# Result scatters to rows of their own, target rows worked out on GpSimd, and two steps moved in GpSimd's order

## The edit

Empty places of tile j now have rows of their own behind the 4097 rows of results (4097 + 128 j + place), so no two scatters write one row, and a scatter no longer waits for the one before it. VectorE's two operations that work out the target rows, for each of the two parts of the list, go; GpSimd does them with eight, each waiting for the one before: for the first part after gather 3, for the second after gather 12 and scatter 6. At the second part of the list gathers 11 and 12 are issued one after the other, and scatter 6 after both; before, scatter 6 stood between them. The two splits of the second recurrence's weights into high and low halves move from after scatters 0 and 2 to after scatters 12 and 14.

```diff
-    y_dram = nc.dram_tensor("y_rows", (2 * NTOK + 1, D), F32, kind="Internal").ap()
+    y_dram = nc.dram_tensor("y_rows", (2 * NTOK + 1 + STILES * P, D), F32, kind="Internal").ap()
...
+            iota(spare_row[:, :], [[P, STILES]], 2 * NTOK + 1, 1)
...
+            def targets(first, end):
+                of = slice(first, end)
+                then_wait(pool.tensor_scalar(target[:, of], signed_row[:, of], 0.0, None, ALU.is_equal))
+                then_wait(pool.tensor_tensor(target[:, of], target[:, of], spare_row[:, of], ALU.mult))
+                then_wait(pool.tensor_tensor(target[:, of], target[:, of], signed_row[:, of], ALU.add))
+                then_wait(pool.tensor_scalar(size[:, of], signed_row[:, of], -2.0, float(NTOK), ALU.mult, ALU.add))
+                then_wait(pool.tensor_scalar(signed_row[:, of], signed_row[:, of], 0.0, None, ALU.is_lt))
+                then_wait(pool.tensor_tensor(size[:, of], size[:, of], signed_row[:, of], ALU.mult))
+                then_wait(pool.tensor_tensor(target[:, of], target[:, of], size[:, of], ALU.add))
+                then_wait(pool.tensor_copy(row_of_y[:, of], target[:, of]))
+
             def scatter_y(j):
-                pool.wait_ge(s_target, 1 if j < FIRST else 2)
                 pool.wait_ge(y_out, j + 1)
-                if j >= 1:
-                    pool.wait_ge(y_st[(j - 1) % 4], 16 * ((j - 1) // 4 + 1))
...
             for j in range(FIRST):
                 gather_h(j, j if j < 4 else j % 2, EARLY * P)
+                if j == 3:
+                    targets(0, FIRST)
                 if j >= 5:
                     scatter_y(j - 5)
-                if j in (5, 7):
-                    split_rec((j - 1) // 2)
...
             for j in range(FIRST, STILES):
                 gather_h(j, j % 2)
-                scatter_y(j - 5)
+                if j == FIRST + 1:
+                    scatter_y(j - 6)
+                    targets(FIRST, STILES)
+                if j > FIRST:
+                    scatter_y(j - 5)
+                if j in (17, 19):
+                    split_rec((j - 13) // 2)
...
                         if (k, s) == (15, 2):
                             keep_early()
-                            rows_of_results(0)
...
-            def rows_of_results(c):
-                tiles = (slice(0, FIRST), slice(FIRST, STILES))[c]
-                link(ve.tensor_scalar(of_second[:, tiles], of_second[:, tiles], 0.0, float(NTOK), ALU.is_lt, ALU.mult))
-                ve.tensor_tensor(row_of_y[:, tiles], of_second[:, tiles], row_of_slot[:, tiles], ALU.add).then_inc(s_target, 1)
...
             expert_tile(8, 0)
-            rows_of_results(1)
```

More of the change, by code:

```diff
@@ L145, in adaln_ffn @@
         row_of_y = sb("row_of_y", [P, STILES], I32)
-        of_second = sb("of_second", [P, STILES])
+        signed_row = sb("signed_row", [P, STILES])
+        spare_row = sb("spare_row", [P, STILES])
+        target = sb("target", [P, STILES])
+        size = sb("size", [P, STILES])
         root = sb("root", [P, 2, TILES])
@@ L284, in adaln_ffn @@
         s_empty = sem("s_empty")
-        s_target = sem("s_target")
         s_tanh = sem("s_tanh")
@@ L1512, in list_rows @@
                 signed = bank[b][:, 196:196 + n]
-                link(ve.tensor_copy(of_second[:, tiles], signed))
-                ve.scalar_tensor_tensor(row_of_slot[:, tiles], of_second[:, tiles], -1.0, of_second[:, tiles],
+                link(ve.tensor_copy(signed_row[:, tiles], signed))
+                ve.scalar_tensor_tensor(row_of_slot[:, tiles], signed_row[:, tiles], -1.0, signed_row[:, tiles],
                                         ALU.mult, ALU.max).then_inc(s_route, 1)
-            def rows_of_results(c):
-                tiles = (slice(0, FIRST), slice(FIRST, STILES))[c]
-                link(ve.tensor_scalar(of_second[:, tiles], of_second[:, tiles], 0.0, float(NTOK), ALU.is_lt, ALU.mult))
-                ve.tensor_tensor(row_of_y[:, tiles], of_second[:, tiles], row_of_slot[:, tiles], ALU.add).then_inc(s_target, 1)
             def list_words(c):
```

## What the kernel has to compute

```python
h = scan(lambda h, z: tanh(h * leak + sigmoid(h @ Wh.T + z @ Wz.T + b) * z))          # 64 steps
gate_hidden = einsum('nh,erh->ner', h, W_A)
topk_scores, topk_idx = top_k(sqrt(sum(gate_hidden ** 2)), 2)                          # 2 of 8 experts
y = einsum('nef,ehf->neh', silu(einsum('ner,efr->nef', gate_hidden, W_B)) * einsum('nh,efh->nef', h, W_up), W_down)
x = x + einsum('neh,ne->nh', y, softmax weights of the two)
h2 = scan(lambda h, x: tanh(x @ Wx + b + h @ Wh))                                      # 64 steps
out = x + bitlinear(gelu(bitlinear(h2, w1)), w2)
```

## The kernel as it stood

| what | value |
| --- | --- |
| time, median of 3 (lowest to highest) | 382.89 us (380.89 to 383.64) |
| profiled execution: its time / its span | 377.31 us / 375.6 us |
| busy: TensorE (PE), VectorE (DVE), ScalarE (ACT), GpSimd (POOL) | 321.8, 251.5, 230.6, 192.9 us |
| chain that ended last: share of `y_rows<-z_lo,row_of_y` DMAs | 9.7% |
| 39 scatters L555 on POOL: one / idle before them | 991 ns / 62.2 us |
| POOL iota of 128x16 f32 (`token_id`), mean of 2 | 144 ns |
| POOL L528, 4 operations that each wait for the one before: idle before them | 0.2 us |
| result copy L673 of tile 33: starts, lasts; scatter of tile 33 starts | 263.61, 0.38; 264.86 us |
| PE busy in 175.50:200.00, 200.00:250.00 and 250.00:270.00 | 24.50, 50.00, 20.00 us |

### One profiled run, no edit

The page is one execution under the profiler, slowest core; times in us unless marked ns, Lnnn a source line. Parts: engine busy times, 40 slices in busy tenths (PEclk is TensorE's granted clock), DMA queues, the critical chain, the costliest instruction groups (busy, mean ns, idle before and its releaser), DMA issues.

```text
span 375.6 us, 11755 instructions
## 1 busy us (share of the span) xinstructions
PE 321.8 (86%) x3815; PEld 225.8 (60%) x3816; DVE 251.5 (67%) x836; ACT 230.6 (61%) x692; POOL 192.9 (51%) x186
## 2 busy tenths in 40 slices
PE   2587777777776899999999999999997899999983
PEld 2344454444453466665777777777776678888852
DVE  5556766758898669576546662444344999999774
ACT  2356666665556755454555555555554889989982
POOL 5649999999793356435465554545231122212230
PEclk9999999997699899999999999999999999999999
DMA  8993174581114387774545544544212213220001
GB/s 217 200 400 128 44 265 132 218 301 52 42 44 138 117 269 245 239 245 127 156 127 152 167 154 126 166 142 151 75 58 86 79 49 117 72 82 30 31 30 56
DMA packets 24272, 51.90 MB, mean 138 GB/s; under 512 B 3466, under 2 KB 16266, under 8 KB 23340
## 3 DMA queue, kind: packets, MB, share of 16 engines
q0 software_dynamic: 5824, 28.84, 23.6%
q1 hardware_dynamic: 18136, 22.59, 19.8%
q10 hardware_dynamic: 276, 0.01, 0.0%
HBM read 37.92 MB, written 13.50 MB: 137 GB/s over the span
## 4 chain that ended last, share of the span: by engine, by line
PE 37%; DVE 13%; DMA 11%; issue 6%; ACT 2%; POOL 1%; DVEq 0%; POOLq 0%; SPq 0%; ACTq 0%
DMA y_rows<-z_lo,row_of_y 10%; PE bank L1039 9%; PE bank L1015 9%; PE bank L1002 3%; PE bank L1027 3%; DVE peak L1716 2%; PE bank L992 2%; PE bank L1174 2%; PE bank L832 1%; PE bank L1144 1%; DVE wrec L1665 1%; DVE stage L1670 1%; DVE h_lo L1760 1%; DMA z_hi<-token_rows,row_of_slot 1%; PE bank L839 1%
## 5 line engine op out<-in xcount | busy, mean ns | idle before, releaser
L555 POOL DMA_INDIRECT y_rows<-z_lo,row_of_y x39 | 38.6, 991 | 62.2 <-DMA y_rows<-z_lo,row_of_y 26.6
L1562 DVE TENSOR_TENSOR wrec<-bank,wrec 128x512 f16<-128x512 f32 x39 | 26.9, 691 | 63.3 <-ACT wrec L679 63.1
L832 PE MATMUL bank<-h_hi,wrec_hi 128*128 128x32 f16 x512 | 43.4, 180 | 27.4 <-ACT h_hi L637 25.9
L832 PEld LDWEIGHTS bank<-h_hi,wrec_hi 128*128 128x128 f16 x512 | 33.8, 97 | 54.1 <-ACT h_hi L637 48.1
L1015 PE MATMUL bank<-wup_s,xgt 128*128 x234 | 62.9, 379 | 0.4 <-issue 0.4
L1039 PE MATMUL bank<-wdn_s,wrec 128*128 x468 | 58.5, 273 | 0.3 <-ACT wrec L679 0.3
L1039 PEld LDWEIGHTS bank<-wdn_s,wrec 128*128 128x128 f16 x468 | 44.5, 97 | 15.4 <-issue 2.1
L582 POOL TENSOR_SCALAR z<-z_hi,quant 128x1024 f16<-128x1024 f32 x15 | 16.8, 1119 | 64.0 <-DVE quant L1730 64.0
L545 POOL DMA_INDIRECT z_hi<-token_rows,row_of_slot x37 | 36.3, 981 | 25.0 <-issue 12.4
L673 ACT ACTIVATE z_lo<-bank 128x256 f32<-128x256 f32 x39 | 14.9, 383 | 46.2 <-PE bank L1039 46.2
L832 PE MATMUL bank<-h_hi,wrec_lo 128*128 128x32 f16 x512 | 42.1, 177 | 0.0
(11 more groups left out here) (257 smaller groups left out, 892.1 us busy)
## 6 DMA issues: line engine op xcount, KB each, us to landing
stage<-wup POOLq DMA_DIRECT2D x2, 2048.0 KB, 10.8
token_rows<-ga_s SPq DMA_DIRECT2D x16, 256.0 KB, 2.9
stage<-wdn POOLq DMA_DIRECT2D x2, 2048.0 KB, 10.3
z_lo<-y_rows SPq DMA_DIRECT2D x32, 128.0 KB, 2.2
stage<-wb SPq DMA_DIRECT2D x2, 1024.0 KB, 12.8
token_rows<-hs_out SPq DMA_DIRECT2D x16, 128.0 KB, 2.1
stage<-w SPq DMA_DIRECT2D x4, 512.0 KB, 4.0
stage<-x_tm SPq DMA_DIRECT2D x4, 512.0 KB, 4.1
```

The lines of the kernel that those rows point to most:

```text
L555: pool.indirect_dma_start(out=y_dram[:, :], in_=y_sb[j % 4][:, :], in_offset=None, out_offset=bass.IndirectOffsetOnAxis(ap=row_of_y[:, j:j ...
L832: mm(fm(par)[:, ft, cols], w[:, m, kt, fcols], h_hi[pp][:, kt, pcols], start=False, stop=True, skip_group_check=True)
L1562: ve.tensor_tensor(act_t[:, 1, :, :].rearrange("p k t -> p (k t)"), bank[(7, 3)[par]][:, :], act_t[:, 0, :, :].rearrange("p k t -> p (k t) ...
```

## Timing with the edit

Faster: a run takes 0.57% less time than it did.

Over 20 executions of each kernel the changed kernel took 377.4 us in the median and the one before 380.15 us; the ratio is 0.9943, with a 95% interval of 0.9919 to 0.9966. (It leaves out executions over 1.5% above the fastest of their kernel, of which the kernel before has more; the two medians, which are of all executions, divide to 0.9928.) The ratio means 2.2 us less (0.0057 x 380.15), and its interval allows 1.3 to 3.1 us. The forecast was 3.0 us less, a ratio of 0.992. (The 382.89 us of the first table come from 3 executions. Those of one kernel lie over 2% apart, 376.5 to 385.5 us for the kernel before, so all that follows goes by ratios.)

A forecast was written before the change was run, and what follows sets the result against it. With TensorE busy without a gap from 175.5 to 270 us, scatters were taken to cost only at the expert tiles' start and the tail. 1.5 + 1.55 + 0.2 = 3.25 us, taken as 3.0, gave 379.9 us, range 377.0 to 382.7.

The forecast's parts named there:

- within 1%: Predicted outcome class for the whole kernel's time: chance 0.59, against 0.34 faster and 0.07 slower by over 1%.
- The start of the expert tiles, 1.5 us: Start of expert tiles: unordered scatters and moved splits let gathers 6 to 10 go earlier, winning 1.5 of TensorE's 2.7 us wait.
- cost nothing, ordered or not: From 175.5 to 270 us TensorE is busy without a gap, so scatters there were said to cost nothing.
- The targets, priced at 1.6 us from a small iota: Eight target operations ahead of gather 13: about 1.6 us, at the iota's 144 ns and 0.05 us between two.
- the forecast's way to slower: Gather 13 comes 1 to 2 us after 169.94, each split delays another gather 1 us; total 384.5 us.
- The splits "should fit": Splits at tiles 17 and 19 should fit in front of gathers needed only some microseconds later; no cost given.
- The end, 1.55 us: Tail: the last scatter, held by no order, can start at about 282.75 instead of 284.29, 1.55 us sooner.
- the read-back moves with it: Tail: the read-back at 288.07, which the second recurrence waits for, moves with the last scatter, 1.55 us sooner.
- The recurrence, 0.2 us: Inside the recurrence: two operations gone from VectorE give perhaps 0.2 us.
- The rival of the forecast: Late targets and splits make TensorE wait 3 us more while the tail returns 1.5: 384.5 us.

## Looking back

### Why the prediction was right, and which of its terms were not

The forecast was 3.0 us less, mostly "within 1%", from 1.5 us at the start of the expert tiles, 1.55 us at the end and 0.2 us in the recurrence. Measured were 2.2 us less (ratio 0.9943, interval 0.9919 to 0.9966), so size and sign held. The main cause is the missing order of the scatters. With the order alone put back into the changed kernel, its ratio to the kernel before was 1.0119 (1.0066 to 1.0172) instead of 0.9943, and the stretch from the copy of result 0 to that of result 38 grew from 148.9 to 154.3 us. In the kernel before, with spare rows (a row of its own for every empty place) and without the order and nothing else of the change, the ratio was 0.9938 (0.9900 to 0.9976), the whole gain; with spare rows and the order kept it was 0.9994 (0.9959 to 1.0030).

That the sum came out is in part luck, since it lacks a loss and has too much at the end. By the traces, about 1.5 us are won before result 12 (forecast 1.5) and 1.2 at the end (1.55), nothing in the recurrence (0.2), and 0.6 to 1.9 us are lost after result 12, for which the forecast had no term. The traces thus add up to 0.8 to 2.1 us, the times to 2.2 (1.3 to 3.1).

- *The start of the expert tiles, 1.5 us.* Right in kind and in size: a scatter that waits holds back the gather behind it. From the copy of result 0 to that of result 12 the two traces of the kernel before took 51.6 and 51.7 us, the changed kernel 50.2. The figure is net: the missing order gives 1.5 to 1.8 us, the splits gone from there 1.6 to 2.1, and the target operations on GpSimd take about 2: with the splits at their old place and no order, the stretch took 50.0 us with the targets on VectorE and 52.0 with them on GpSimd.
- *From 175.5 to 270 us scatters "cost nothing, ordered or not".* That was read from one trace in which TensorE had no gap, and it does not hold for GpSimd's new program: with the order back, the changed kernel took 100.9 us from result 12 to result 38, without it 98.7. In the old program the kernels with the order took 96.8 to 98.1 us there, the one without it 96.9, so up to 1.3 us may lie there too.
- *The targets, priced at 1.6 us from a small iota.* The first group took 2.4 us: eight operations of 0.19 to 0.30 us with 0.07 to 0.09 us between them; the second took 2.6 us. And the forecast did not ask what the first group delays: gather 4 went from 129.81 to 130.66, and TensorE waited 1.2 us for it. Gather 13, which the forecast's way to slower had at 1 to 2 us later than 169.94, came at 168.21; the gathers before it had come sooner too.
- *The splits "should fit".* They do not. Moved alone, they made the kernel before slower: 1.0051 (1.0015 to 1.0087). In the changed kernel gather 20 came 1.9 us later than before (197.41 against 195.52), and TensorE waited 0.7 us for it. From result 12 to result 38 the changed kernel took 98.7 us, and 96.9 with the splits back at their old place, so this costs about 1.7 us, as much as the splits cost at their old place; that is why moving them back left the ratio at 0.9960 (0.9921 to 0.9999). With splits and first targets placed where GpSimd waited before the first results, and the second targets later, the ratio was 0.9872 (0.9824 to 0.9921); with the second targets on VectorE as well, 0.9817 (0.9764 to 0.9870). GpSimd needs 1.28 us for each gather and each scatter, so its slack is 1.2 us in a period of 3.75, and that does not hold a piece of 1.9 us. (1.28 us are 0.98 of the instruction and 0.30 before the next.)
- *The two gathers in a row.* The forecast gave them nothing, and nothing of them shows: with scatter 6 back between them the ratio was 0.9910 (0.9876 to 0.9945).
- *The end, 1.55 us.* The traces show about 1.2: from the last result's copy to the end 94.1 us in two ordered kernels that send empty places to row 0, and 92.8 to 93.4 us in eight kernels with spare rows. But the reason given, that the last scatter need not wait, is the smaller part of it. With the order kept and spare rows alone, the last scatter started 1.23 us behind its result's copy; it had been 2.42, and 0.79 without the order. And "the read-back moves with it" holds less than the starts suggest: counted from the start of the last result's copy, the read-back was issued after 6.2 us in the kernel before, 4.9 with spare rows and order, and 4.8 in the changed kernel. The scatters before the last landed sooner once the empty places had rows of their own, and that brought nearly all of it. In the times this part does not show: the kernel before with spare rows and only the last four scatters free had 1.0019 (0.9976 to 1.0063), which allows a gain of 0.9 us and not the 1.55, and spare rows alone 0.9994 (0.9959 to 1.0030). Its share of the 2.2 us stays open.
- *The recurrence, 0.2 us.* Nothing. VectorE's timeline of the kernel before, and then of the changed one, from one scan to the next:

```profile
119.03 0.43 DVE L1300 TENSOR_TENSOR_SCAN bank<-bank,terms 128x128 f32<-128x128 f32 x1
...
120.32 0.17 DVE L1519 TENSOR_SCALAR of_second<-of_second 128x11 f32<-128x11 f32 x1
120.53 0.17 DVE L1520 TENSOR_TENSOR row_of_y<-of_second,row_of_slot 128x11 int32<-128x11 f32 x1
120.69 0.43 DVE L1300 TENSOR_TENSOR_SCAN bank<-bank,terms 128x128 f32<-128x128 f32 x1
```

```profile
118.77 0.43 DVE L1317 TENSOR_TENSOR_SCAN bank<-bank,terms 128x128 f32<-128x128 f32 x1
...
120.45 0.43 DVE L1317 TENSOR_TENSOR_SCAN bank<-bank,terms 128x128 f32<-128x128 f32 x1 [0.43 <-DVE taken L1513]
```

The scans are 1.66 us apart with the two operations in between and 1.68 without. They stood in a gap that VectorE has there anyway (0.43 us idle in the changed kernel).

The rival of the forecast, by which late targets and splits cost more than the order gives, named the right loss: the kernel that has splits and targets elsewhere is 1.3% faster than the changed one (0.9817 against 0.9943). In the changed kernel the loss only did not outweigh the gain.

### What to carry to other kernels

When an engine issues DMAs in program order for several streams, a wait on a landing in one stream is paid by the next issue of another. Measure it by a stretch between two results, and not by the share of the chain that the scatters have, nor by the sum of the waits for gathers, which here rose from 2.7 to 3.3 us while the start got 1.5 us shorter. Work that can be moved on such an engine belongs where the engine waits before the streams start, not between two issues, even if the average slack looks sufficient. Rows that hold rubbish are best kept apart: with a row of its own for each, both the reason for the order and the slow landings are gone. And a stretch in which the engine has no gap in one trace is not proof that a wait elsewhere costs nothing in it.

### What the runs showed of the hardware that was not expected

Scatters with many rows of the same target landed later. In the kernel before, scatters 36 and 37 took 3.1 us from start to landing. With every empty place on a row of its own, and the order back at the last four scatters of the changed kernel, the chain of waits shows scatters 37 and 38 like this:

```profile
279.71 2.39 DMA y_rows<-z_lo,row_of_y
...
282.87 3.40 DMA y_rows<-z_lo,row_of_y
```

So scatter 37 landed in 2.4 us instead of 3.1. The last one did not land sooner: it took 3.28 us in the kernel before, 3.40 here, and 4.16 in the kernel before with spare rows and only the last four free. A scatter that starts sooner beside others thus gave back part of what it won. That writes to one row wait for one another is the obvious reading of the first and was not tested by itself. The instruction's own time on GpSimd is 0.95 to 1.11 us in the kernel before and the changed one. The Trainium skill's page Perfetto Trace Analysis says, in its section on SWDGE instructions, that the profiler ends such an instruction when its descriptors are written, and not when the data has moved; the traces agree, since 1 us of instruction stands beside 2.4 to 3.4 us to landing.

TensorE's signal for a finished result can come late. In the changed kernel the matmuls of result 9 start at 168.85 and last 1.47 us, but ScalarE's copy, which waits for their signal, starts at 172.69, just when TensorE goes on after a wait for a gather (timeline of all engines, rows left out):

```profile
168.85 1.47 PE L1056 MATMUL bank<-wdn_s,wrec 128*128 x12
...
172.46 0.23 PEld L1009 LDWEIGHTS bank<-ident,z_hi 128*128 128x128 f16 x4 [0.90 <-DMA z_hi<-token_rows,row_of_slot]
...
172.69 0.38 ACT L690 ACTIVATE z_lo<-bank 128x256 f32<-128x256 f32 x1 [3.37 <-remote]
```

The same tile shows it, by 2.4 us, in three of the five traces with GpSimd's targets just before scatter 7. The long delays are not scattered at random: in the changed kernel they stand at results 9, 14 and 16 (2.4, 1.0 and 0.8 us), and gathers 13, 18 and 20, four tiles on, are the ones that come behind the targets and the splits. With the splits behind gathers 24 and 28 they stood at results 21 and 25 (1.1 us each), again four before the late gathers 25 and 29. Delays of 0.5 to 0.8 us stand in the second trace of the unchanged kernel as well (TensorE's timeline, then ScalarE's), where the first trace had none:

```profile
182.07 1.52 PE L1039 MATMUL bank<-wdn_s,wrec 128*128 x12
```

```profile
184.23 0.38 ACT L673 ACTIVATE z_lo<-bank 128x256 f32<-128x256 f32 x1 [1.68 <-PE bank L1039]
```

So the short ones are no mark of the change. In the fastest kernel, which has no such work among its gathers, there was none of either kind. Why a late gather should hold the signal of a result already worked out stays open, and so does whether the execution or the recording of the trace causes it; it is a reason not to read differences of 1 us from one pair of traces.
